# 3x3 convolutions in split precision: the third product set packed into spare partition rows

### What does this kernel compute?

```python
# x: (8, 96, 96, 96); two residual blocks, each on a group norm of its input
x = x + L0(gn(x))       # four 7-tap depthwise directions -> weights by channel attention ->
                        # weighted sum -> 3x3 convolution, 96 to 96 channels
x = x + L1(gn(x))       # linear attention and a Fourier branch -> 1x1, 3x3 depthwise, 1x1
# the kernel folds the 1x1, 3x3 depthwise and 1x1 maps of L1 into one 3x3 convolution,
# 96 to 96 channels, of the softmax-weighted q of the image
```

### What was edited?

The buffers of data and of weights get 128 partitions. ScalarE copies high data of channels 0 to 31 to partitions 96 to 127 of the high buffer, and those of channels 32 to 63 to partitions 96 to 127 of the low buffer; the low weights of these channels stand in the same partitions of the two weight tiles. The last 32 channels are copied three times, shifted by a row each, into a ring of 96 partitions, so that three products cover their nine taps. A tile then sums 9 + 9 + 3 = 21 products. The first group of L1 in each image still sums 27. The copy of the sums' spare 32 partitions moves from ScalarE to a DMA, the staging buffer of results has two slots instead of three, and the order of the work on ScalarE and a few positions are set anew.

```diff
-RES = 3
+RES = 2
+RING = 3
+RP = GR * EP + 2
-EARLY_TAPS = 10
+EARLY_TAPS = 8
-SUMS_AFTER = (0, 0, 1, 1, 1, 1)
+SUMS_AFTER = (0, 0, 0, 1, 1, 1)
-HID_AT = 7
+HID_AT = 6
+UNITS_AFTER = (2, 5)
-Q_AHEAD, SPLIT_FIRST = 8, 4
+Q_AHEAD, SPLIT_FIRST = 8, 6
...
+            def move_spare(b, ch):
+
+                c0, c1 = spare(ch)
+                sp.wait_ge(combo, (b * NCH + ch + 1) * DIRS)
+                sp.dma_start(accs[c0:c1, ch % 2].rearrange("p r c -> p (r c)"), acc[C:LANES].rearrange("p r c -> p (r c)"))\
+                    .then_inc(spare_moved, 16)
...
+            def pack_weights(w_a, w_b, w_2, done):
+
+                act.activation(w_a[C:LANES], a_lo[0:SPARE], ACT.Identity)
+                act.activation(w_b[C:LANES], a_lo[SPARE:2 * SPARE], ACT.Identity)
+                for k in range(3):
+                    last = act.activation(w_2[SPARE * k:SPARE * (k + 1)], a_lo[2 * SPARE:C, 3 * k:3 * k + 3, :], ACT.Identity)
+                last.then_inc(done, 1)
+
+            def pack_rows(j, r0, done):
+
+                r1 = min(H - 1, (j + 1) * GR)
+                run = slice((r0 + 1) * EP + 1, (r1 + 2) * EP)
+                act.activation(e_hi[C:LANES, run], e_hi[0:SPARE, run], ACT.Identity)
+                act.activation(e_lo[C:LANES, run], e_hi[SPARE:2 * SPARE, run], ACT.Identity)
+                for k in range(3):
+                    at = (j * GR + k) * EP
+                    last = act.activation(ring[SPARE * k:SPARE * (k + 1), j % RING, 0:RP - 1],
+                                          e_hi[2 * SPARE:C, at:at + RP - 1], ACT.Identity)
+                last.then_inc(done, 1)
+
+            def pack_l1(i, j):
+
+                act.wait_ge(e_hi_ready, i * U_E + min(U_E, 2 * j + 3))
+                if j > RING:
+                    act.wait_ge(fin_ready, i * NG + j - RING + 1)
+                pack_rows(j, GR - 1 if j == 1 else j * GR + 1, l1_packed)
+
+            def pack_l0(b, j, second):
+
+                act.wait_ge(fg_hi, b * CHUNKS + min(H - 1, (j + 1) * GR) // CR + 1)
+                if j >= RING:
+                    act.wait_ge(conv_ready, b * (NG + 1) + j - RING + 1)
+                elif second:
+                    act.wait_ge(fin_ready, (b - 1) * NG + NG - RING + j + 1)
+                pack_rows(j, 0 if j == 0 else j * GR + 1, l0_packed)
...
             def fg_high(b, ch):
 
-                c0, c1 = spare(ch)
                 act.wait_ge(combo, (b * NCH + ch + 1) * DIRS)
                 act.activation(rows(e_hi, ch * CR, CR), acc[0:C], ACT.Identity).then_inc(fg_hi, 1)
-                act.activation(accs[c0:c1, ch % 2], acc[C:LANES], ACT.Identity).then_inc(spare_moved, 1)
...
+                att_softmax(b)
+                copy(HID_AT + 1)
+                fg_high(b, 0)
+                copy(HID_AT + 2)
+                fg_high(b, 1)
+                copy(HID_AT + 3)
+                pack_l0(b, 0, second)
+                fg_high(b, 2)
+                copy(HID_AT + 4)
+                pack_l0(b, 1, second)
+                fg_high(b, 3)
+                copy(HID_AT + 5)
+                pack_l0(b, 2, second)
+                fg_high(b, 4)
+                pack_l0(b, 3, second)
+                fg_high(b, 5)
+                pack_l0(b, 4, second)
+                fg_high_spare(b, 0, second)
+                pack_l0(b, 5, second)
+                fg_high_spare(b, 1, second)
+                pack_l0(b, 6, second)
+                pack_l0(b, 7, second)
+                pack_l0(b, 8, second)
+                begin(0)
+                pack_l0(b, 9, second)
+                begin(1)
+                pack_l0(b, 10, second)
+                pack_l0(b, 11, second)
+                begin(2)
+                xn(b)
...
-            def conv(i, whi, wlo, done, ready, between={}, low_ready=lambda: None, halves=()):
+            def conv(w_a, w_b, w_2, done, ready, between={}, low=None, halves=()):
...
+                        whole = conv_ps[0:C, (j + 1) % 2, h, 0:TR * W]
+                        lanes = C if low is not None and j == 0 else LANES
                         for t in CENTRE_FIRST:
                             dst, a0, n, dx = tap(t)
-                            pe.matmul(dst, whi[:, t, :], rows(e_hi, a0, n, dx), start=(t == CENTRE_FIRST[0]), stop=False)
-                            pe.matmul(dst, whi[:, t, :], rows(e_lo, a0, n, dx), start=False, stop=False)
-                        if (j, h) == (0, 0):
-                            low_ready()
-                        for t in CENTRE_LAST:
-                            dst, a0, n, dx = tap(t)
-                            last = pe.matmul(dst, wlo[:, t, :], rows(e_hi, a0, n, dx), start=False, stop=(t == CENTRE_LAST[-1]))
+                            pe.matmul(dst, w_a[0:lanes, t, :], rows(e_hi, a0, n, dx, lanes), start=(t == CENTRE_FIRST[0]), stop=False)
+                            pe.matmul(dst, (w_a if lanes == C else w_b)[0:lanes, t, :], rows(e_lo, a0, n, dx, lanes), start=False, stop=False)
+                        if lanes == C:
+                            if h == 0:
+                                low()
+                            for t in CENTRE_LAST:
+                                dst, a0, n, dx = tap(t)
+                                last = pe.matmul(dst, a_lo[:, t, :], rows(e_hi, a0, n, dx), start=False, stop=(t == CENTRE_LAST[-1]))
+                        else:
+                            for dx in range(3):
+                                last = pe.matmul(whole, w_2[:, dx, :], ring_rows(j, h, dx - 1), start=False, stop=(dx == 2))
...
```

More of the change, by code:

```diff
@@ L84 @@
 LEAD = 9
-EARLY_TAPS = 10
+EARLY_TAPS = 8
 UNIT_USES, UNIT_AT = 17, AT_ROWS + 5
 assert UNIT_AT + (LEAD - 2) * UNIT_USES <= AT_E
-SUMS_AFTER = (0, 0, 1, 1, 1, 1)
+SUMS_AFTER = (0, 0, 0, 1, 1, 1)
 GN_AT = sum(SUMS_AFTER) + 2
-HID_AT = 7
+HID_AT = 6
+UNITS_AFTER = (2, 5)
+assert HID_AT + 5 == NG - 1 and len(UNITS_AFTER) == UNITS - LEAD - 1
 XN = STATS
-Q_AHEAD, SPLIT_FIRST = 8, 4
+Q_AHEAD, SPLIT_FIRST = 8, 6
 VROWS, BEHIND = 3, 2
@@ L142, in build @@
         lo0 = nc.sbuf_base - 2 * EBYTES
-        e_hi = nc.alloc_sbuf_tensor_at("e_hi", [C, EN], F32R, offset=lo0)
-        e_lo = nc.alloc_sbuf_tensor_at("e_lo", [C, EN], F32R, offset=lo0 + EBYTES)
+        e_hi = nc.alloc_sbuf_tensor_at("e_hi", [LANES, EN], F32R, offset=lo0)
+        e_lo = nc.alloc_sbuf_tensor_at("e_lo", [LANES, EN], F32R, offset=lo0 + EBYTES)
         z = nc.alloc_sbuf_tensor_at("z", [W, C, H], F32, offset=lo0)
@@ L168, in build @@
         krow = nc.alloc_sbuf_tensor_at("krow", [W, VROWS, TR, C], F32, offset=r0_ + RBYTES)
-        a_hi = nc.alloc_sbuf_tensor_at("a_hi", [C, 9, C], F32R, offset=r0_ + 2 * RBYTES)
+        a_a = nc.alloc_sbuf_tensor_at("a_a", [LANES, 9, C], F32R, offset=r0_ + 2 * RBYTES)
         accs = nc.alloc_sbuf_tensor_at("accs", [C, NSPARE, CR, W], F32, offset=r0_)
@@ L173, in build @@
         assert NSPARE * CR * W * 4 <= 2 * RBYTES and 3 * KT * LANES * 4 <= 2 * RBYTES + ABYTES
-        wp_hi, wp_lo = sb("wp_hi", [C, 9, C], F32R), sb("wp_lo", [C, 9, C], F32R)
+        wp_a, wp_b, wp_2 = sb("wp_a", [LANES, 9, C], F32R), sb("wp_b", [LANES, 9, C], F32R), sb("wp_2", [C, 3, C], F32R)
+        ring = sb("ring", [C, RING, RP], F32R)
         arena3 = sb("arena3", [128, 2 * ABYTES // 4])
@@ L178, in build @@
         bk = nc.alloc_sbuf_tensor_at("bk", [C, 9, C], F32, offset=k0 + ABYTES)
-        squares = [nc.alloc_sbuf_tensor_at(f"squares{n}", [LANES, CR * W], mybir.dt.bfloat16, offset=k0 + n * ABYTES)
-                   for n in range(2)]
+        a_b = nc.alloc_sbuf_tensor_at("a_b", [LANES, 9, C], F32R, offset=k0 + ABYTES)
+        a_2 = sb("a_2", [C, 3, C], F32R)
+        squares = [nc.alloc_sbuf_tensor_at(f"squares{n}", [LANES, CR * W], mybir.dt.bfloat16, offset=at)
+                   for n, at in enumerate((k0 + ABYTES, s0))]
         assert CR * W * 2 <= ABYTES
@@ L225, in build @@
         x1_stored = sem("x1_stored")
-        consts_set, wc_ready, wc_copied, wp_hi_ready, wp_ready = map(sem, (
-            "consts_set", "wc_ready", "wc_copied", "wp_hi_ready", "wp_ready"))
+        consts_set, wc_ready, wc_copied, wp_hi_ready, wp_ready, wp_packed = map(sem, (
+            "consts_set", "wc_ready", "wc_copied", "wp_hi_ready", "wp_ready", "wp_packed"))
         x_stat = sem("x_stat")
@@ L255, in build @@
         pads_zero, e_hi_ready, e_ready, a_hi_ready = map(sem, ("pads_zero", "e_hi_ready", "e_ready", "a_hi_ready"))
+        a_packed, l1_packed, l0_packed = sem("a_packed"), sem("l1_packed"), sem("l0_packed")
         fin_ready, fin_copied = sem("fin_ready"), sem("fin_copied")
@@ L269, in apart, with rows, ring_rows @@
             eng.sem_inc(waits_passed[eng.engine], 1)
-        def rows(buf, r0, n, dx=0):
+        def rows(buf, r0, n, dx=0, lanes=C):
             at = (r0 + 1) * EP + 1 + dx
-            return buf[:, at:at + n * EP].rearrange("p (r c) -> p r c", c=EP)[:, :, 0:W]
+            return buf[0:lanes, at:at + n * EP].rearrange("p (r c) -> p r c", c=EP)[:, :, 0:W]
```

(80 more changed lines are left out.)

### What does the profiler show before the change?

One profiled execution on the slowest core, in us unless ns is written; L12 is line 12 of the kernel. 1 busy time (PEld: TensorE's weight loads), 2 busy tenths in 40 slices (PEclk: granted clock), 3 DMA queues, 4 the chain that ended last, 5 costly groups with the idle time before them and its releaser, 6 DMA issues.

```text
span 3629.8 us, 58136 instructions
## 1 busy us (share of the span) xinstructions
PE 3450.1 (95%) x21950; PEld 2879.8 (79%) x21950; DVE 2541.6 (70%) x2989; ACT 1578.9 (43%) x2819; POOL 208.0 (6%) x376
## 2 busy tenths in 40 slices
PE   3679999999999999999999999999999999999998
PEld 2367879977898778978799787997889886997877
DVE  7978975798838976679756997489875797652040
ACT  3424942267312872239512584126722286112620
POOL 1000000100001000100001000110000100010000
PEclk8889999999999999999999999999999999999999
DMA  5363314622155211732137231462216431251002
GB/s 146 122 203 101 106 34 108 175 94 87 29 151 153 100 64 24 213 109 87 50 66 217 77 111 24 115 186 86 74 33 187 122 104 51 34 182 33 1 11 30
DMA packets 86766, 353.75 MB, mean 97 GB/s; under 512 B 14304, under 2 KB 14448, under 8 KB 86352
## 3 DMA queue, kind: packets, MB, share of 16 engines
q1 hardware_dynamic: 63296, 263.55, 22.0%
q0 software_dynamic: 23184, 86.33, 11.3%
HBM read 198.83 MB, written 150.99 MB: 96 GB/s over the span
## 4 chain that ended last, share of the span: by engine, by line
PE 71%; issue 12%; DVE 12%; ACT 3%; DMA 1%; POOL 0%; DVEq 0%; ACTq 0%; SPq 0%; POOLq 0%
PE banks L1043 17%; PE banks L1049 17%; PE banks L1044 17%; DVE feat L753 10%; PE banks L1067 4%; PE banks L1057 4%; PE banks L1131 3%; PE banks L1087 2%; PE banks L1073 2%; PE banks L1074 2%; PE banks L1020 1%; ACT xrow L578 1%; PE banks L1080 1%; DMA feat<-feats_d 1%; DVE qneg L768 1%
## 5 line engine op out<-in xcount | busy, mean ns | idle before, releaser
L753 DVE SCALAR_TENSOR_TENSOR feat<-xin,wt,feat 128x1152 f32<-128x1152 f32 x1116 | 1503.9, 1408 | 28.0 <-ACT feat L518 26.1
L1043 PE MATMUL banks<-e_hi,wp_hi 96*96 96x384 f32 x1728 | 585.5, 339 | 11.4 <-DVE e_lo L916 10.0
L1043 PE MATMUL banks<-e_hi,a_hi 96*96 96x384 f32 x1728 | 588.1, 341 | 0.0
L1044 PE MATMUL banks<-e_lo,wp_hi 96*96 96x384 f32 x1728 | 584.6, 339 | 0.0
L1044 PE MATMUL banks<-e_lo,a_hi 96*96 96x384 f32 x1728 | 583.5, 338 | 0.0
L598 ACT ACTIVATE res<-banks 96x768 f32<-96x768 f32 x96 | 77.6, 808 | 665.3 <-PE banks L1049 665.1
L1067 PEld LDWEIGHTS banks<-mats,z 96*96 96x96 f32 x3072 | 293.5, 168 | 57.2 <-issue 46.5
L1049 PE MATMUL banks<-e_hi,a_lo 96*96 96x384 f32 (+1 forms) x1728 | 335.9, 338 | 0.0
L1049 PE MATMUL banks<-e_hi,wp_lo 96*96 96x384 f32 (+1 forms) x1728 | 335.7, 338 | 0.0
L530 ACT ACTIVATE squares<-feat 128x1152 bf16<-128x1152 f32 x192 | 225.5, 1174 | 212.6 <-DVE feat L753 210.4
L1043 PEld LDWEIGHTS banks<-e_hi,wp_hi 96*96 96x96 f32 x1728 | 280.1, 162 | 38.8 <-issue 10.3
(11 more groups left out here) (155 smaller groups left out, 4587.5 us busy)
## 6 DMA issues: line engine op xcount, KB each, us to landing
feats_d<-feat SPq DMA_DIRECT2D x160, 576.0 KB, 2.9
feat<-feats_d SPq DMA_DIRECT2D x160, 576.0 KB, 5.7
xin<-in_xp SPq DMA_DIRECT2D x48, 688.5 KB, 6.3
feat<-in_x SPq DMA_DIRECT2D x64, 432.0 KB, 6.1
res<-in_x POOLq DMA_DIRECT2D x96, 288.0 KB, 4.4
out<-x POOLq DMA_DIRECT2D x96, 288.0 KB, 2.8
out<-res POOLq DMA_DIRECT2D x96, 288.0 KB, 4.3
xin<-in_xp SPq DMA_DIRECT2D x48, 229.5 KB, 6.8
```

Source lines behind the costliest of these rows:

```text
L753: dve.scalar_tensor_tensor(out=dst, in0=src, scalar=wt[:, third(ch), d * KT + k:d * KT + k + 1], in1=dst, op0=ALU.mult, op1=ALU.add).then_ ...
L1043: pe.matmul(dst, whi[:, t, :], rows(e_hi, a0, n, dx), start=(t == CENTRE_FIRST[0]), stop=False)
L1044: pe.matmul(dst, whi[:, t, :], rows(e_lo, a0, n, dx), start=False, stop=False)
```

### What were the times without the change?

| what | value |
| --- | --- |
| median of three runs | 3631.79 us (3629.14 to 3631.98) |
| the profiled execution | 3631.39 us |
| its span | 3629.8 us |
| TensorE busy | 3450.1 us, 95% |
| VectorE busy | 2541.6 us, 70% |
| ScalarE busy | 1578.9 us, 43% |
| chain that ended last, by engine | PE 71%, issue 12%, DVE 12%, ACT 3%, DMA 1% |
| the three product sets of the tiles in that chain | L1043 17%, L1044 17%, L1049 17% |

### Faster or slower?

The edit saved 5.1% of the run time.

The kernel with the change takes 3446.89 us (median of four runs, 3442.19 to 3451.18) against 3630.53 us on the same chip: a ratio of 0.9494, with a 95% interval of 0.9477 to 0.951. The profiled execution has a span of 3446.7 us.

What follows compares the result with a forecast made beforehand. The prediction took TensorE to bound both 3x3 convolutions: 393 us less for products would give 3239 us, and about 65 us charged back for VectorE made 3302 us, within 3248 to 3385 us.

Steps and rivals of the forecast that it cites:

- The price of a product: In both 3x3 convolutions, 6 products fewer in each of 368 tiles, at 0.178 us each, save 393 us.
- ScalarE's copies: In each group of eight rows, five added copies cost ScalarE 4.5 us, fitting beside TensorE's 7.5 us for 42 products.
- the charge for VectorE in L0: In L0, VectorE becomes the slower engine and takes back 9 us an image for seven images, about 65 us.
- The feared case: Copies stand in line with TensorE: 188 groups x 4.5 us = 846 us, about 4085 us; chance of slower 0.04.

### Why the gain was half of what was forecast

I forecast 3302 us, within 3248 to 3385 us, and 3446.89 us was measured: faster as forecast, outside the range. The main cause lies in the first half of L0's convolutions. L0 lost six products a tile as L1 did, worth 205 us over the eight images, and became 33.9 us shorter. Its first six groups of 8 rows are paced by VectorE's row of weighted products, splits and sums: they take 63.2 us where TensorE needs 44.8, and 48.8 us when that row's loads and products are cut short.

**The price of a product was right.** The forecast priced 6 products less in 368 tiles, 0.178 us each, at 393 us. A tile still takes 3.73 us for 21 products, 18 of them over 128 rows, so rows 96 to 127 are free, and L1's convolutions fell by 186.3 us, where 188 would be the whole of their share.

**ScalarE's copies were priced right too.** The forecast had 4.5 us of copies a group beside 7.5 us of TensorE; 4.3 us was measured (three of the copies have 777 elements, not the 977 that I took, and each costs a little more than by the element). ScalarE is busy for 74 of 93.8 us in L1, and L1 does not wait for it. With four of five copies of L0 left out, 41 us an image, L0 became only 7.7 us shorter.

**The step that failed is the charge for VectorE in L0**: "I charge 9 us an image for seven images, about 65 us in all". The mechanism, VectorE becoming the slower engine beside L0, was right; the term was mis-sized. In the middle images L0 takes 118.7 us, where 24 tiles of 3.73 us and the 6.3 us up to the next stage make 95.9: 22.8 us an image, not 9, and 171 us of the 205 over all eight.

The first six of the twelve groups hold 18.4 us of the 22.8. Three products less in each tile, 12.8 us of TensorE's time, made L0 only 2.6 us shorter, so TensorE does not pace it. What does is VectorE's row together with what it waits for. With the reloads of its inputs cut to a quarter the six groups took 52.5 us, with three of four weighted products cut to a quarter 55.8 us, with both 48.8 us: all but 4.0 of the 18.4 us lost. These shares overlap with two that the change itself had put there by its order of the work. The x rows of the first group (to which L0's result is added), loaded into a slot of their own ahead of L1's last stores, made the six groups 56.4 us: VectorE had waited 8.9 us for that load, which was issued behind a store 7.1 us after L0's start, where that store had come 1.7 us after it before. The copies, which hold the splits of the spare rows back by 2.2 and 4.2 us, made them 55.6 us when four of five were left out. These two were not tried together, so it stays open whether a better order alone would bring back what the short reloads and products did. The other six groups lose 4.5 us an image to the next image's depthwise taps on VectorE: with these cut to 2 of 12 rows they took 44.9 us.

The 9 us were worked out from no row. I had set VectorE's busy time, 88.35 us, beside a convolution of about 91 us, and named its waits for reloads, splits and sums without a price. But a row that alternates with transfers and with another engine is not as long as its busy time. From the image's first weighted product to the last statistics of L0's result it was 150.5 us long with 108.3 us busy, and it stayed 148.2 us long. Of its waits for TensorE, 20.8 us, 1.0 us was left; waits for the x rows, for the splits, for the spare rows and for reloads took their place. It also begins no earlier against L0: the first product stands 31.3 us ahead of L0 before and 31.5 us after, since the attention weights are made with five groups of L1 to go instead of four, and these take 39.3 us where they took 40.2. There was little room to begin earlier: VectorE had waited 178.3 us in all at that place for TensorE, and now waits 21.1 us. A row of nearly the same length, begun at the same lead, ends at nearly the same place.

**Two smaller terms were missing.** The attention blocks grew by 26.2 us, up to 5.4 us an image; two taps of 1.41 us moved there, which is argued from the diff and was not tried alone. The start up to the first L0 grew by 10.9 us: TensorE there waits 23.9 us for the first copies, where it had waited 10.0 us for a split. With these, 393 us less 171 for L0, 37 for the two and 2 for L1 make the 183 us between the profiled spans.

**The feared case did not come.** ScalarE's queue serialising with TensorE was priced at 846 us for 188 groups, 4085 us in all. The trace has 552 copies into the ring, three a group, so 184 groups, and the sum would be about 4067 us; the copies run beside the products.

**The clock has a share.** In the first six groups the granted clock was 0.89, and 1.00 before. In the middle images TensorE is idle there for 12.8 of the 18.4 us and busy for 5.6 us more than 44.8; in the other six groups it is idle for 2.6 and busy for 1.9 us more. Where it did not wait the clock did not fall: with the next image's taps cut short, the other six groups had 0.1 us of idle time and a granted clock of 1.00. The slower products come with the waiting; what a full clock alone would give back was not tried.

### What carries over to other kernels?

When the bounding engine gets a fifth less work in two stages, ask of each stage which row of work becomes the bound, and take that row's length with its waits for transfers and for other engines, not its busy time; take out only the waits that the change removes, look for what fills their place, and look at where the row starts. At a stage's border, look at which load is issued behind which store, and on what that store waits: a copy moved behind another engine's work moves the load too. A copy added to an engine with idle time is cheap in time and still dear in order, if a short operation that others wait for stands behind it.

### What did the runs show of the hardware?

A move of 144 KB between partitions took 7.2 us to land among reloads of 576 KB and 3.7 us among reloads of 144 KB, against 1.16 us as a copy on ScalarE; by time the two came out alike here. And a starved TensorE ran at a granted clock of 0.89 over 62.3 us in which it was busy for 49.95 us, where a busy one had 1.00: in the middle images about 40 of an L0's 504 products came 0.32 us after the one before, the lower of the clock's two levels (1.2 GHz), and the rest of them mostly 0.178 us, the upper one (2.4 GHz).
